# Copying the mask rows of three stacks together, loading the next max rows ahead of late loads, and ending on V's last projection

**Trace summary.** The page is one execution under the profiler, slowest core; times in us unless marked ns, Lnnn a source line. Parts: engine busy times, 40 slices in busy tenths (PEclk is TensorE's granted clock), DMA queues, the critical chain, the costliest instruction groups (busy, mean ns, idle before and its releaser), DMA issues.

```text
span 169.3 us, 3550 instructions; the slowest of 8 cores (163.6 to 169.3 us)
## 1 busy us (share of the span) xinstructions
PE 146.4 (86%) x1328; PEld 97.5 (58%) x1328; DVE 110.5 (65%) x295; ACT 79.3 (47%) x152; POOL 45.9 (27%) x110
## 2 busy tenths in 40 slices
PE   0479989999999999896799909999998999999943
PEld 0368768886576765663355605665655675676431
DVE  4788774674969679584969934989993330045352
ACT  3227796741132241314547405556568666582310
POOL 4475908700030303000222301222332541221010
PEclk9999999999999999999789975999999999999995
DMA  7799654749752441542554884000000000000003
GB/s 132 236 311 347 192 166 124 197 127 265 216 156 64 126 86 23 141 127 59 146 67 58 187 220 175 4 2 4 0 4 1 5 2 4 0 4 0 0 0 124
DMA packets 15928, 17.35 MB, mean 102 GB/s; under 512 B 2656, under 2 KB 12384, under 8 KB 15656
## 3 DMA queue, kind: packets, MB, share of 16 engines
q1 hardware_dynamic: 15912, 17.14, 38.0%
HBM read 7.93 MB, written 0.52 MB: 50 GB/s over the span
## 4 chain that ended last, share of the span: by engine, by line
PE 62%; DVE 15%; ACT 9%; DMA 8%; issue 2%; POOL 2%; SPq 1%; DVEq 0%; ACTq 0%
PE banks L959 10%; PE banks L1061 10%; PE banks L1014 10%; PE banks L1046 8%; PE banks L1018 8%; DVE junk L753 5%; PE banks L1069 4%; DMA ks<-in_x 4%; DMA qs<-mt 4%; PE banks L1021 3%; DVE rest L799 2%; DVE mx L756 2%; ACT pt L647 2%; ACT split L563 2%; PE banks L1107 2%
## 5 line engine op out<-in xcount | busy, mean ns | idle before, releaser
L647 ACT ACTIVATE pt<-banks 128x512 f32<-128x512 f32 (+3 forms) x72 | 40.9, 599 | 28.9 <-PE banks L1046 28.2
L753 DVE CUSTOM_DVE_ANT_0 junk<-banks,strip 128x512 bf16<-128x512 f32 x64 | 42.6, 685 | 5.1 <-PE banks L959 4.7
L959 PE MATMUL banks<-ks,qs 96*128 96x512 bf16 x96 | 36.9, 401 | 3.0 <-DVE mx L753 2.1
L522 POOL TENSOR_SCALAR_AFFINE_SELECT pt<-pt 32x128 f32<-32x128 f32 x64 | 19.6, 309 | 66.1 <-ACT pt L647 65.3
L1046 PE MATMUL banks<-qs,ks 106*128 106x128 bf16 (+7 forms) x288 | 28.6, 226 | 5.1 <-DMA qs<-mt 4.0
L1046 PEld LDWEIGHTS banks<-qs,ks 106*128 106x128 bf16 x288 | 21.2, 100 | 15.5 <-DMA qs<-mt 4.3
L756 DVE TENSOR_REDUCE mx<-banks 128x1 f32<-128x512 f32 x32 | 22.0, 687 | 6.3 <-PE banks L959 6.2
L1061 PE MATMUL banks<-pt,vg 128*32 128x128 f32 (+7 forms) x576 | 24.4, 288 | 0.6 <-POOL pt L522 0.6
L959 PEld LDWEIGHTS banks<-ks,qs 96*128 96x128 bf16 x96 | 9.3, 100 | 18.9 <-DVE mx L753 9.2
L493 POOL TENSOR_TENSOR w_lo<-ks,w_hi 128x512 fp32r<-128x512 f32 x8 | 10.3, 1284 | 30.0 <-ACT w_hi L547 30.0
L1061 PEld LDWEIGHTS banks<-pt,vg 128*32 128x32 f32 x576 | 13.3, 112 | 7.6 <-issue 2.9
(11 more groups left out here) (95 smaller groups left out, 184.9 us busy)
## 6 DMA issues: line engine op xcount, KB each, us to landing
ks<-split SPq DMA_DIRECT2D x48, 128.0 KB, 2.4
ks<-in_x SPq DMA_DIRECT2D x8, 256.0 KB, 6.6
qs<-split SPq DMA_DIRECT2D x24, 64.0 KB, 2.0
ks<-in_wk SPq DMA_DIRECT2D x4, 256.0 KB, 7.1
ks<-in_wq SPq DMA_DIRECT2D x4, 256.0 KB, 5.4
ks<-in_wv SPq DMA_DIRECT2D x1, 1024.0 KB, 9.5
wo_sb<-in_wo SPq DMA_DIRECT2D x1, 1024.0 KB, 8.8
ks<-k_rows SPq DMA_DIRECT2D x4, 160.0 KB
```

The source lines that it names most:

```text
L522: pool.affine_select(out=blk, in_=blk, compare_op=ALU.is_ge, fill=0.0, base=0, pattern=[[0, HG], [1, OWN]], channel_multiplier=-1).then_in ...
L647: act.activation(dst, src, ACT.Exp, scale=Q_SCALE).then_inc(s_exp, 1)
L753: dve.tensor_tensor_reduce(junk[:, AT[x] % RING, :], ring_bank(x), strip[:, :], 1.0, LOW, ALU.add, ALU.max, dst).then_inc(s_emptied, 1)
L959: pe.matmul(bank, qs[0:TERMS, t, j, i * P:(i + 1) * P], ks(t)[0:TERMS, j, c * CH:(c + 1) * CH], start=True, stop=True).then_inc(s_filled, 1)
```

**Old kernel.**

- time, median of 3 runs: 170.48 us (169.85 to 171.85)
- profiled execution: 171.4 us; span of its slowest core (core 3) 169.3 us
- spans, cores 0 to 7: 163.6, 163.8, 168.1, 169.3, 164.8, 167.4, 166.3, 165.9 us
- mean granted TensorE clock, cores 0 to 7: 0.995, 0.981, 0.955, 0.955, 0.973, 0.959, 0.962, 0.979
- busy on core 3: PE 86%, DVE 65%, ACT 47%, POOL 27%
- PE's wait for max rows of stack 1: core 0 1.9, core 2 2.1, core 3 4.0, core 5 2.0, core 7 2.7 us
- granted clock, core 3, 80 to 90 / 90 to 100 / 100 to 110 / 110 to 120 us: 0.83 / 0.97 / 0.69 / 1.00

**Reference program.**

```python
h = layernorm(x)
q, k, v = h @ Wq.T + bq, h @ Wk.T + bk, h @ Wv.T + bv      # 32 heads of 16
scores = where(causal, einsum('bhqd,bhkd->bhqk', q, k) / 4, -inf)
x = x + (softmax(scores) @ v) @ Wo.T + bo
flat = layernorm(x)
probs = softmax(flat @ router_w.T + router_b)              # 8 experts, top 2
w = gates of the top 2, normalised to sum 1
x = x + einsum(einsum(flat, A) * w, Bm) * 0.5              # rank 16 each
```

**Modification.** Three orders change, and no computation. In the projections' list ("k", 3, 1) now comes ahead of ("v", 7, 0), and `ROOMS` places the same 41 ring items anew: 3, 5, 1, 3 and 5 behind projections 15 to 19, where it was 2, 6, 1, 6 and 3 (of which the last took what was left, 2). In SyncE's list the mask rows of stacks 1 and 2 go up beside those of stack 0, ahead of the max rows of stack 0; the max rows of stack 1 go ahead of the loads of `xq`, `bo`, `wo`, `down` and `lb`.

```diff
-        ("k", 3, 0), ("v", 5, 0), ("v", 6, 0), ("q", 3, 0), ("v", 7, 0), ("k", 3, 1)]
+        ("k", 3, 0), ("v", 5, 0), ("v", 6, 0), ("q", 3, 0), ("k", 3, 1), ("v", 7, 0)]
@@
-ROOMS = {9: 6, 10: 6, 11: 2, 12: 5, 13: 3, 14: 2, 15: 2, 16: 6, 17: 1, 18: 6, 19: 3}
+ROOMS = {9: 6, 10: 6, 11: 2, 12: 5, 13: 3, 14: 2, 15: 3, 16: 5, 17: 1, 18: 3, 19: 5}
@@
             move_parts(8)
             sp.wait_ge(s_pool, POOL_CONSTS - 2)
             sp.wait_ge(s_masks, 2)
-            mask_rows(0)
+            for t in range(NT - 1):
+                mask_rows(t)
             load_max_rows(sp, 0)
             for n in range(9, NSPLIT):
                 move_parts(n)
-            for t in range(1, NT):
-                mask_rows(t)
+            mask_rows(NT - 1)
+            load_max_rows(sp, 1)
 
             sp.wait_ge(s_proj, NPROJ)
             for n in range(NSPLIT - SB, NSPLIT):
@@
             sp.dma_start(bo_row[:, :], bo.to_broadcast([P, D])).then_inc(s_xq, 16)
-            load_max_rows(sp, 1)
             sp.dma_start(wo_sb[:, :, :], wo).then_inc(s_wo, 16)
```

**Forecast.** The prediction took TensorE to bound the kernel around the change, stopped by two seams. Its terms, 2.1 + 1.2 + 1.2 = 4.5 us, gave 166.0 us, range 163.6 to 168.4.

**Outcome.** Faster: a run takes 3.4% less time than it did.

The changed kernel takes 165.02 us (median, 164.24 to 165.24), the kernel before 170.92 us beside it (169.85 to 171.85): a ratio of 0.966, 95% interval 0.958 to 0.974, or 5.9 us. In the profiled executions (171.4 us before, 164.24 us after) the slowest core's span went from 169.3 to 162.2 us, and the spread among the cores from 5.7 us to 1.2. The profiled execution after is the fastest of the four. The ratios leave out runs that count as slow, so in the first four experiments they stand against three of the seven runs of the kernel before on that chip (168.25 to 169.63 us, where all seven have a median of 171.49), and can be compared with each other but not with the 0.966 here; in the profile of the second experiment only cores 4 to 7 are read for the same reason.

The account below looks back on a forecast made before the run.

Parts of the forecast that it names:

- the stall would go: Start of round 1: TensorE's wait for stack 1's max rows goes, 4.0 us on core 3, about 2.1 countable.
- The condition that it gave: Copy of stack 1's max rows: issued near 89.4, landing near 96.6 even at 7.2 us, ahead of 97.7.
- The seam's own price: End of projections: with V last, one 0.6 us copy stands before the first exp; worth 1.2 us.
- The clock's price: Behind the long stall and the first seam: fewer stops give back about 1.2 us of lowered granted clock.
- 2.1 (stall): Start of round 1: the core that ends last after the change can count on about 2.1 us.
- The forecast's way to a slower end: Round 0 starts late behind mask rows and the clock falls: about 172.5 us; slower by over 1% had chance 0.04.

Follow-up runs that it names:

- the first four experiments: Against the kernel before: V last with new ROOMS alone, 166.67 us; max rows ahead alone, 167.47; mask rows together alone, 166.98; both SyncE parts, 166.50.
- the second experiment: Kernel before with only the copy of stack 1's max rows moved ahead of the late loads: 167.47 us, ratio 0.990.

**Why the prediction was right.**

**The main cause.** In the kernel before, SyncE was still issuing mask rows and the loads of `xq` and `bo` when the max rows of stack 1 were ready, and issued their copy 5.1 us late (core 3). So TensorE stood idle for 1.0 to 4.0 us at the start of round 1 of the attention, and on most cores ran at a lower clock behind that wait and behind the last projection. In its profiled execution the changed kernel shows neither: from the second max rows to round 1's first scores it takes 8.34 us on every core, where it took 9.48 to 12.50. On the slowest core 4.2 us went there, 2.1 us in the stretch ahead of it, with the end of the projections, and 1.5 us in the stretch behind it. The measured time fell from 170.92 to 165.02 us. With the mask rows moved alone no core waited for the copy, and that stretch was 8.34 us again. With the stall made again in the otherwise changed kernel, by putting the copy behind all the late loads, the kernel took 171.95 us, 6.7 us more than with the copy behind only two of them.

**The stall was read rightly.** The prediction said that SyncE issued the copy 5 us after VectorE had the rows ready, and that the stall would go. It went on all cores. The condition that it gave, a landing near 96.6 us at worst, was easily met: the copy landed 2.1 us after an issue at 87.5.

**Whose doing it was, it had only half.** It named both the order of the max rows and the mask rows that left the stretch. Each part was run alone on a chip on which the kernel before took 168.25 to 172.52 us (seven runs, median 171.5). Alone, the mask rows moved away took away the whole stall (167.0 us); the order alone left half a microsecond of it on one of the four cores that are read (167.5 us); and with the other parts in place the order shows no gain in the time (165.2 us without it, ratio 0.965, against 0.966 for the whole change), though one core's weight load then waited 0.4 us for the copy. What counts is whether the copy lands in the 8.3 us between the rows and round 1's first scores. The prediction priced the third part, V's last projection at the end, by what it does to the compute engines alone. That part moves k's last projection forward, and SyncE waits for its parts, so the whole of SyncE's list behind it came 2.9 us earlier. Alone it took 166.7 us, with the stall down to 0 to 2.1 us. Both parts of SyncE's list without V's took 166.5 us.

**The seam's own price was too high.** The prediction put V last at 1.2 us beside the clock, because TensorE's idle of 1.28 us would go and the first exp would stand behind one short copy only. At full clock the stretch with the end of the projections took 21.6 us in the old order and 20.84 in the new: 0.75 us. TensorE's idle did not go: 1.23 us of it stand inside V's last projection. The first exp did not come earlier either (13.57 us behind the first max rows, where it was 13.28). What did shrink is VectorE's idle before the cut of k's last block, from 2.69 to 1.69 us, while its busy time in the stretch stayed at 16.7 us.

**The clock's price was too low.** It said 1.2 us, on the ground of low clocks behind both stops. TensorE's busy time fell by 3.8 us for the same matmuls, from the slowest core before to the slowest after. Behind the projections the low clock cost 1.1 to 2.1 us in a core's span, behind the stall 1.3 to 2.7 us (the stretch there took 8.08 us at full clock and 9.35 to 10.80 at the lower one, in the kernel before). The Trainium skill, in "TensorE: Matmul & The Clock Gate", section "What's actually happening", says that the gate is set by how busy the array has been, with the two states 2.4 and 1.2 GHz; the stretches at a granted clock of 0.50, right behind a wait, agree with it.

**The sum.** The prediction had 2.1 (stall) + 1.2 (seam) + 1.2 (clock) = 4.5 us and 166.0; the measurement is 5.9 us and 165.0. By the means of eight profiled cores, 1.9 us went at the end of the projections, of which 0.75 is order and 1.2 clock; 2.3 us at the stall; and 0.7 us behind it (about 1.0 of clock, less 0.3 us, as this stretch took 8.08 us at full clock behind a stall and takes 8.36 without one). That is 4.9 us, and 4.7 us of mean span, as the end is a little longer. The rest of the gain is that the time is that of the slowest core: before, the cores lay 5.7 us apart by how long the stall was and which clock dips each had met, after it 1.2 us. The seam's term was too high and the clock's too low, and these errors offset each other in part, so the total came out nearer than its terms. The term for the clock was mis-sized: it allowed 1.2 us, and core 3, the slowest before, had lost 1.3 us to the first dip (22.90 us against 21.6 at full clock) and 1.8 us to the second (9.88 against 8.08).

**What did not happen.** The forecast's way to a slower end, parts of stack 3 and max rows of stack 0 held back by the mask rows, did not show: the copy of stack 0's max rows was issued at 68.50 instead of 66.52 us, and no core waited for it.

**What stays open.** Why the low clock behind the projections meets some cores and not others, under the same idle, no run here settles. With V last it was rarer (7 of 32 cores against 19 of 28), but each kernel was profiled once, and in one of the four kernels with V last it still met five cores of eight. V's place and the new `ROOMS` were only changed together, so their shares of the 0.75 us are not known.

**What to carry to other kernels.**

When an engine waits for a small transfer, look at what the issuing queue was doing when the data was ready, and at every wait in its list ahead of that transfer: a projection moved, a few bulk copies moved, or the transfer itself moved can each free it, and their gains do not add up. Price a stall of TensorE as its length and, where the clock falls, the slower matmuls behind it, read from stretches of equal work at either clock. Where the metric is the slowest of many cores, a cause that strikes some cores only is worth more than its mean.

**What the runs showed of the hardware.**

- In the kernel after, stretches of the same work came out the same to 0.02 us at full clock on all eight cores (20.83 to 20.85, 8.34 to 8.35 us). With such a yardstick a low clock is seen and priced on each core for itself.
- In the kernel before, after waits of 2.0 and 4.0 us (cores 5 and 3) the granted clock was 0.50 in 100 to 105 us, and after 1.3, 2.1 and 2.7 us (cores 6, 2 and 7) 0.66 to 0.74; after waits of 1.0, 1.4 and 1.9 us (cores 1, 4 and 0) it stayed at 1.00. With V's projection moved alone, two waits of 2.0 and 2.1 us were followed by no fall at all. After 4.3 us and more it fell on eight cores of eight.
- A copy of 4 KB (two of them) landed 1.7 to 2.3 us after its issue with little ahead of it (the kernel after), 3.2 to 6.0 us behind `xq` and `bo` (the 165.2 us kernel), and 7.5 to 8.6 us behind all of `xq`, `bo`, `wo`, `down` and `lb` (the 171.95 us kernel). The Trainium skill, in "DMA: Bandwidth & Descriptors", section "Queues, rings and completion order", says that on each DMA engine descriptors are consumed in ring order; the order of the three landings agrees with it. The place in the list sets when a transfer is issued and also what it stands behind.
- Issuing is not free: `xq`'s two loads held SyncE for 3.07 us in the kernel before and for 0.85 us after the change, and the mask rows of stacks 1, 2 and 3 (the `ks` part of each) took 0.85, 1.66 and 2.44 us when they were issued in a row.
